# Latent attention: row sums of the probabilities added up on GpSimd, one sum product per chunk, two banks for the values

**Profiler page.** The page is one execution under the profiler, slowest core; times in us unless marked ns, Lnnn a source line. Parts: engine busy times, 40 slices in busy tenths (PEclk is TensorE's granted clock), DMA queues, the critical chain, the costliest instruction groups (busy, mean ns, idle before and its releaser), DMA issues. The chain is left out here.

```text
span 2912.4 us, 30829 instructions
## 1 busy us (share of the span) xinstructions
PE 2312.7 (79%) x10172; PEld 1072.8 (37%) x10173; DVE 1422.2 (49%) x3159; ACT 643.1 (22%) x1118; POOL 757.8 (26%) x1105
## 2 busy tenths in 40 slices
PE   8999972886899998648999984468999843699980
PEld 3334331444344443214444441223333323344540
DVE  4987761333532212746566663834656514222226
ACT  2121210112002221113434432323333201002220
POOL 0010002331541113632333342711111102501215
PEclk9999986997899999869999997579999975799995
DMA  6002103225106775545434423130000046002225
GB/s 233 20 31 87 36 0 97 79 83 204 52 19 214 253 260 188 172 154 113 95 91 103 102 60 117 44 120 2 2 16 16 16 143 202 20 22 90 90 82 163
DMA packets 124336, 283.40 MB, mean 97 GB/s; under 512 B 20015, under 2 KB 44335, under 8 KB 117040
## 3 DMA queue, kind: packets, MB, share of 16 engines
q1 hardware_dynamic: 99264, 219.27, 23.6%
q0 software_dynamic: 20336, 54.08, 6.3%
q10 hardware_dynamic: 4608, 8.39, 0.8%
HBM read 209.16 MB, written 67.74 MB: 95 GB/s over the span
## 5 line engine op out<-in xcount | busy, mean ns | idle before, releaser
L1904 DVE CUSTOM_DVE_ANT_0 D_scores<-D_ps,D_mask 128x256 f32<-128x256 f32 (+1 forms) x512 | 174.1, 387 | 79.5 <-PE D_ps L1800 76.2
L1651 POOL TENSOR_SCALAR_AFFINE_SELECT D_probs<-D_probs 128x256 f32<-128x256 f32 x256 | 106.4, 421 | 296.1 <-ACT D_probs L1709 295.8
L1709 ACT ACTIVATE D_probs<-D_ps 128x512 f32<-128x512 f32 (+1 forms) x256 | 125.3, 542 | 156.7 <-PE D_ps L1822 156.6
L2684 DVE TENSOR_REDUCE F_neg_max<-F_ps 128x4 f32<-128x2048 f32 (+1 forms) x64 | 94.0, 1490 | 128.2 <-PE F_ps L2579 128.1
L1181 PE MATMUL C_ps<-C_down_shared,C_hs 128*128 128x512 f32 x256 | 123.9, 633 | 38.0 <-DVE C_hs L1345 23.8
L3186 PE MATMUL G_ps<-G_gate_up,G_xgT 128*128 x304 | 139.3, 602 | 0.0
L1169 PE MATMUL C_ps<-C_xT,C_up_shared 128*128 128x512 f32 x256 | 119.5, 606 | 4.6 <-issue 4.6
L1169 PE MATMUL C_ps<-C_xT,C_gate_shared 128*128 128x512 f32 x256 | 116.6, 595 | 3.0 <-issue 2.2
L297 PE MATMUL A_ps<-A_wo,A_h 128*128 128x512 f32 x160 | 87.0, 695 | 34.7 <-DVE A_h L407 34.7
L2409 POOL TENSOR_SCALAR_AFFINE_SELECT F_probs<-F_probs 128x512 f32<-128x512 f32 x64 | 42.6, 677 | 265.1 <-ACT F_probs L2480 265.1
L2480 ACT ACTIVATE F_probs<-F_ps 128x1536 f32<-128x1536 f32 (+1 forms) x48 | 76.4, 1592 | 154.0 <-PE F_ps L2595 154.0
(11 more groups left out here) (421 smaller groups left out, 4709.8 us busy)
## 6 DMA issues: line engine op xcount, KB each, us to landing
C_ring<-moe_experts_dram SPq DMA_DIRECT2D x32, 1536.0 KB, 7.5
qk_parts<-D_parts SPq DMA_DIRECT2D x32, 384.0 KB, 2.5
choice_rows<-G_y SPq DMA_DIRECT2D x38, 256.0 KB, 2.0
A_c<-ctx_dram SPq DMA_DIRECT2D x8, 1024.0 KB, 9.0
slot_rows<-C_y ACTq DMA_DIRECT2D x32, 256.0 KB, 7.4
D_q_stack<-qk_parts SPq DMA_DIRECT2D x16, 384.0 KB, 4.8
D_k_stack<-qk_parts SPq DMA_DIRECT2D x16, 384.0 KB, 7.7
B_res<-B_xg SPq DMA_DIRECT2D x20, 256.0 KB, 2.3
```

The costliest lines, as they stand in the source:

```text
L1651: last = nc.gpsimd.affine_select(now[:, :, 0:P], now[:, :, 0:P], [[0, 2], [1, P]], ALU.is_ge, 0.0, base=0, channel_multiplier=-1)
L1709: nc.scalar.activation(probs[at % 2][:, 2 * pair:2 * pair + 2, 0:w], ps[:, 4 + unit % 3, :].rearrange("p (h q) -> p h q", h=2)[:, :, 0:w], ...
L1904: last = nc.vector.tensor_tensor_reduce(scores[:, u % 2, h, first:256], ps[:, 2 + u % 2, h * 256 + first:(h + 1) * 256], mask32[:, 0, 0, f ...
L2684: last = nc.vector.tensor_reduce(neg_max[n % 2][:, :, t], ps[:, 0:GROUP, at:at + w], AX_X, ALU.max, negate=True)
```

**Old kernel.**

- time of three runs, median: 2909.86 us
- the profiled execution's own time, and its span: 2914.14 us, 2912.4 us
- TensorE, VectorE, ScalarE, GpSimd busy over the span: 79%, 49%, 22%, 26%
- the latent attention in the trace: about 1905 to 2370 us
- TensorE busy in 2060 to 2160, 2160 to 2260, 2260 to 2346 us: 96.77 of 100, 97.09 of 100, 69.64 of 86 us
- GpSimd busy in 2160 to 2260 us: 15.93 of 100 us
- a GpSimd product of two 128x512 f32 tiles (line 2403): 1.27 us
- VectorE's reciprocal of 128x512 (line 2696), the product behind it (line 2697): 3.35 us, 0.69 us

**Task.**

```python
scores = jnp.einsum('bqhd,bkhd->bhqk', q, k) * scale
causal = jnp.tril(jnp.ones((s, s), dtype=bool))
scores = jnp.where(causal[None, None], scores, jnp.finfo(scores.dtype).min)
probs = jax.nn.softmax(scores, axis=-1)
out = jnp.einsum('bhqk,bkhd->bqhd', probs, v).reshape(b, s, H)
return out @ o_w
```

**Change tried.** GpSimd adds the probabilities of the key blocks up in a new tile `added`: after the second unit's cut a copy of 128 queries and an addition of 384, after the third unit's cut two additions of 128 and 256 queries, each for four heads. TensorE makes the sums of a chunk with one product of `ones32` and `added`, as a job in banks 6 and 7, placed behind the product of the first unit of the next chunk. The reciprocal and the division follow that job. The products with the values alternate between banks 4 and 5 by chunk.

```diff
@@ -2218,7 +2218,7 @@
 
     CHUNKS = B * GROUP
     FIRST, LAST, SLOTS = -3, CHUNKS, 6
-    TURN_M = 7
+    TURN_M, SUMS = 7, 3
     ROOM = (1.55, 1.55, 0.5, 0.5)
     SEEN = (((3, 0, 512),), ((2, 0, 384),), ((0, 256, 128), (1, 0, 256)))
     KEYS = (((0, 0, 512),), ((1, 0, 384),), ((3, 256, 128), (2, 0, 256)))
@@ -2271,6 +2271,12 @@
                 now.append(pieces.pop(0))
             if at == TURN_M and 0 <= i + 1 < CHUNKS:
                 now.append(("turn_m", i + 1, 0))
+            if at == SUMS and 1 <= i < CHUNKS:
+                while pieces and pieces[0][2]:
+                    now.append(pieces.pop(0))
+                now.append(("sums", i - 1, 0))
+            if at == 0 and i == CHUNKS:
+                now.insert(0, ("sums", i - 1, 0))
             pieces_at[i, at] = now
             order += [(kind, n) for kind, n, k in now if k == 0]
             done_at[(i - FIRST) * 2 * SLOTS + at] = [(kind, n) for kind, n, k in now if k == pieces_of(kind, n) - 1]
@@ -2315,7 +2321,7 @@
         m_hi, m_mid, m_lo, m_rest = (sb(n, [4 * GROUP, P], t) for n, t in (("m_hi", BF16), ("m_mid", BF16), ("m_lo", BF16), ("m_rest", F32)))
         m_rows = [sb(f"m_rows{j}", [P, S], BF16) for j in (0, 1)]
         probs = [sb(f"probs{u}", [P, GROUP, WIDTH[u]]) for u in range(3)]
-        rden, oT = sb("rden", [P, S]), [sb(f"oT{j}", [P, GROUP, S]) for j in (0, 1)]
+        added, rden, oT = sb("added", [P, GROUP, S]), sb("rden", [P, S]), [sb(f"oT{j}", [P, GROUP, S]) for j in (0, 1)]
         mean_sq, rms, power = sb("mean_sq", [P, 4]), sb("rms", [P, 4]), sb("power", [P, 4])
         ps = ctx.enter_context(nc.psum_tensor("F_ps", [P, 8, 512], F32))
 
@@ -2333,9 +2339,11 @@
             "scores_ready", "max_ready", "max_turned", "m_hi_ready", "m_rest_ready", "m_mid_ready", "m_lo_ready"))
         scoresT_ready, exp_ready, cut_ready, probs_read, pv_in_psum, oT_ready = (sem(n) for n in (
             "scoresT_ready", "exp_ready", "cut_ready", "probs_read", "pv_in_psum", "oT_ready"))
+        first_added, all_added, sums_in_psum, rden_ready = (sem(n) for n in ("first_added", "all_added", "sums_in_psum", "rden_ready"))
         dve_step = sem("dve_step")
         evicted = {"turn_x": xT_ready, "low": low_ready, "rope": raw_ready, "turn": turned_taken, "nope": nope_ready,
-                   "values": v_ready, "out": summed, "turn_m": m_rest_ready}
+                   "values": v_ready, "out": summed, "turn_m": m_rest_ready,
+                   "sums": rden_ready}
 
         block = ctx.enter_context(nc.Block())
 
@@ -2408,6 +2416,26 @@
                     diagonal = probs[u][:, :, at:at + P]
                     last = nc.gpsimd.affine_select(diagonal, diagonal, [[0, GROUP], [1, P]], ALU.is_ge, 0.0, base=0, channel_multiplier=-1)
                 last.then_inc(cut_ready, 1)
+                if u:
+                    pool.wait_ge(cut_ready, 3 * n + u + 1)
+                    add_up(n, u)
+
+            def add_up(n, u):
+                if u == 1:
+
+                    if n:
+                        pool.wait_ge(sums_in_psum, n)
+                    nc.gpsimd.tensor_copy(added[:, :, 0:P], probs[0][:, :, 0:P]).then_inc(first_added, 1)
+                    nc.gpsimd.tensor_tensor(added[:, :, P:S], probs[0][:, :, P:S], probs[1][:], ALU.add).then_inc(first_added, 1)
+                else:
+                    for j, (kb, at, w) in enumerate(reversed(KEYS[2])):
+
+                        if j:
+                            pool.wait_ge(all_added, 2 * n + 1)
+                        else:
+                            pool.wait_ge(first_added, 2 * (n + 1))
+                        nc.gpsimd.tensor_tensor(added[:, :, kb * P:S], added[:, :, kb * P:S], probs[2][:, :, at:at + w],
+                                                ALU.add).then_inc(all_added, 1)
 
             inverse_root(0)
             for i in range(FIRST, LAST + 1):
@@ -2475,8 +2503,10 @@
                 if n and u < 2:
 
                     act.wait_ge(probs_read, 2 * n + u - 1)
+                    act.wait_ge(first_added, 2 * n)
                 elif n:
                     act.wait_ge(pv_in_psum, n)
+                    act.wait_ge(all_added, 2 * n)
                 nc.scalar.activation(probs[u][:], ps[:, 0:GROUP, 0:WIDTH[u]], ACT.Exp, scale=1.0 / np.sqrt(HD)).then_inc(exp_ready, 1)
 
             act.wait_ge(ln1_in, 16)
@@ -2552,6 +2582,12 @@
                     last = nc.tensor.matmul(bank, oT[b % 2][:, k, t * P:(t + 1) * P], wo[:, k, :], start=(k == 0), stop=(k == KD - 1))
                     if k == KD - 1:
                         last.then_inc(out_ready, 1)
+                elif kind == "sums":
+                    pe.wait_ge(all_added, 2 * (n + 1))
+                    for r in range(GROUP):
+                        last = nc.tensor.matmul(bank[r * ROWS:(r + 1) * ROWS, :], ones32[:], added[:, r, :], start=True, stop=True,
+                                                skip_group_check=True)
+                    last.then_inc(sums_in_psum, 1)
                 else:
                     pe.wait_ge(max_ready, 3 * n + 3)
                     nc.tensor.transpose(bank[0:4 * GROUP, 0:P], neg_max[n % 2][:].rearrange("p r t -> p (r t)"), ident[:]
@@ -2601,17 +2637,14 @@
                 pe.wait_ge(cut_ready, 3 * n + u + 1)
                 if u == 0:
                     pe.wait_ge(v_ready, 4 * (b + 1))
-                    if n:
-
-                        pe.wait_ge(oT_ready, n)
+                    if n >= 2:
+
+                        pe.wait_ge(oT_ready, n - 1)
                 for kb, at, w in KEYS[u]:
                     for r in range(GROUP):
                         head = (c * GROUP + r) * HD
-                        nc.tensor.matmul(ps[r * ROWS:(r + 1) * ROWS, 4, kb * P:S], v[b % 2][:, kb, head:head + HD],
+                        last = nc.tensor.matmul(ps[r * ROWS:(r + 1) * ROWS, 4 + n % 2, kb * P:S], v[b % 2][:, kb, head:head + HD],
                                          probs[u][:, r, at:at + w], start=(u == 0), stop=True, skip_group_check=True)
-                    for r in range(GROUP):
-                        last = nc.tensor.matmul(ps[r * ROWS:(r + 1) * ROWS, 5, kb * P:S], ones32[:], probs[u][:, r, at:at + w],
-                                                start=(u == 0), stop=True, skip_group_check=True)
                 last.then_inc(pv_in_psum if u == 2 else probs_read, 1)
 
             pe.wait_ge(ident_in, 16)
@@ -2692,9 +2725,14 @@
 
             def keep_oT(n):
                 b, c = divmod(n, GROUP)
+                dve.wait_ge(sums_in_psum, n + 1)
+                if n:
+
+                    dve.wait_ge(oT_ready, n)
+                nc.vector.reciprocal(rden[:], bank_of("sums", n)).then_inc(rden_ready, 1)
+                dve.wait_ge(rden_ready, n + 1)
                 dve.wait_ge(pv_in_psum, n + 1)
-                steps.after(nc.vector.reciprocal(rden[:], ps[:, 5, :]))
-                nc.vector.tensor_tensor(oT[b % 2][:, c, :], ps[:, 4, :], rden[:], ALU.mult).then_inc(oT_ready, 1)
+                nc.vector.tensor_tensor(oT[b % 2][:, c, :], ps[:, 4 + n % 2, :], rden[:], ALU.mult).then_inc(oT_ready, 1)
 
             def add(n):
                 b, t = divmod(n, 4)
@@ -2708,8 +2746,6 @@
             for i in range(FIRST, LAST + 1):
                 for s in range(SLOTS):
                     unit = unit_in(i, s)
-                    if s == 0 and 0 <= i - 1 < CHUNKS:
-                        keep_oT(i - 1)
                     for at in (2 * s, 2 * s + 1):
                         for kind, n in done(i, at, 1, "nope"):
                             join(n)
@@ -2718,11 +2754,13 @@
                                 dve.wait_ge(mask_in, 16)
                                 nc.vector.tensor_copy(mask[:], mask32[:]).then_inc(presets, 1)
                             maximum(*unit[1:])
-                        for kind, n in done(i, at, 0, "turn", "out", "turn_m"):
+                        for kind, n in done(i, at, 0, "turn", "out", "turn_m", "sums"):
                             if kind == "turn":
                                 rotate(n)
                             elif kind == "out":
                                 add(n)
+                            elif kind == "sums":
+                                keep_oT(n)
                             else:
                                 rest_and_low_maxima(n)
                         ahead = (i + 1) // GROUP + 1
```

**Forecast.** The prediction took TensorE to bound the kernel where the change acts: 17 us saved in chunks, 9 us lost in five rotating chunks and 3 us at the end, -5 us in sum, giving 2904 us, range 2892 to 2914 us.

**Effect.** Run time went up by 2.1%.

The changed kernel took 2972.26 us (median of 10 runs, 2960.29 to 2984.51), the kernel before 2910.4 us on the same chip: a ratio of 1.0209, with a 95% interval of 1.0187 to 1.0232. By that ratio it is slower by 61 us, where 5 us less were forecast; the range ended at 2914 us.

What follows compares the result with a forecast made beforehand.

Steps and rivals of the forecast that it cites:

- TensorE bounds the stretch: From 2160 to 2260 us TensorE, busy 97.09 of 100 us, sets the time; removed sum products save 1.45 us per chunk, 23 us.
- GpSimd's additions fit in its idle time: GpSimd's added work, some 7.5 us a chunk at 1.27 us per 512 elements, fits its idle time except at the end.
- the way to the other side: GpSimd's additions slow VectorE's SBUF operations; rotating chunks lose 4 us each, 2917 us; slower by over 0.2% had chance 0.15.
- The reciprocal's new place costs 9 us in five chunks: In rotating chunks 3, 5, 7, 9 and 11 the mid-chunk reciprocal costs 1.3 to 2.4 us each, 9 us in all.
- a wait for its bank: In rotating chunks, query features two jobs behind the sums use the same banks, so TensorE waits for the reciprocal.
- a slide of the third unit's maximum by some 2 us: In rotating chunks, rotations, join and the maximum TensorE already waited for come some 2 us later, behind reciprocal and product.
- those that get shorter: Chunk 0 gets 2.4 us shorter, nine others 13 us together, the last about 1.5 us: 17 us in the sum.
- The tail loses 3 us: After the last chunk, about 4 us of additions and 1 us of product replace 2 us of products before the reciprocal.
- saving of 1.5 us: The last chunk gets about 1.5 us shorter, counted apart from the 3 us lost at the end.

**Why the prediction was wrong.**

The changed kernel took 2972.26 us where 2904 us were forecast, 2.09% more than the kernel before. The main cause: in the six chunks that rotate features, VectorE reaches the maximum of the third unit 5.6 to 7.3 us late. TensorE, whose list runs in a fixed order, stands still for it (2.9 to 3.2 us in four of the six) or already for the reciprocal ahead of it (3.0 us in the two others), and is then granted only 0.50 to 0.75 of full speed for the next 5 to 7 us. These chunks took 204.0 us instead of 154.4. Three parts of the change make VectorE late, and each hides behind the others. Undoing one alone gave back 26 us at most; with GpSimd's additions cut down and the sums formed and divided at the head of the next chunk, as before, where no jobs are drawn forward either, 48 us of the 61 came back (ratio 1.0045).

- **GpSimd's additions.** An operation of VectorE with two operands in SBUF did not go on while GpSimd added: the rotation's addition took 3.06 us instead of 1.19. With the sums at the head of the chunk, taking the additions out gave 30 us back (ratio 1.0149 to 1.0045); in the changed kernel as it stands it gave about 18 us, and with the jobs counted as spent nothing that can be measured (1.0121 to 1.0108).
- **The sums and the reciprocal in the middle of the chunk.** The reciprocal stands ahead of the rotation, and TensorE waits for it before it may use the bank of the sums again. With the additions cut down and the jobs counted, this place, with the pieces still drawn ahead of the sums, kept the kernel at 1.0108, 18 us over the kernel with the sums at the head and no additions.
- **The jobs drawn forward.** The loop that places the sums finishes a begun job ahead of them without counting its pieces as spent, so that later jobs move to earlier slots. With one line that counts them the kernel took 2949.17 us, 26 us less (ratio 1.0209 to 1.0121).

The nine chunks that rotate nothing took 222.8 us instead of 207.9. They took 213.3 us with the jobs counted, and 215.6 us with a copy in place of the reciprocal, each in one trace; their loss was not split up further.

The steps of the prediction one by one:

- *TensorE bounds the stretch, so 1.45 us less work per chunk are 23 us less, if nothing else waits.* This is the step that failed first. With just these products left out of the kernel before, the time did not change (ratio 0.9991, 0.997 to 1.0012, by the interval at most 9 us less). A share of 97% was read as a bound, but at the end of each unit TensorE needs a maximum or an exponential that comes in its own time, and the products filled the wait: without them the waits for the maxima in chunk 9 grew by 1.19 us. The Trainium skill says in "Trainium Kernel Development and Optimization", section Performance Expectations, that matmul busy time is a bad metric for how close a kernel is to roofline, because matmuls are pipelined. Here 9.55 of the 193.86 us that TensorE was busy in a stretch of 200 us could go without a gain, though what the rows show for it is the waits, not the pipelining.
- *GpSimd's additions fit in its idle time, at 1.27 us per 512 elements, 7.5 us a chunk.* The price was right: 0.61, 3.43 and 2.35 + 1.29 us, 7.7 us in all, and TensorE waited for them only once, for 2.4 us. But they took time from VectorE, and that was named only as the way to the other side, with a loss of 4 us for each rotating chunk and 2917 us. The mechanism was there; the price was too small: these chunks lost 8.3 us each on average, and cutting the additions down alone gave 3.6 us of it back (204.0 to 182.2 us for the six).
- *The reciprocal's new place costs 9 us in five chunks: a wait for its bank, and a slide of the third unit's maximum by some 2 us.* The wait for the bank came where it was forecast, with 1.40 us in chunk 9. Of the slide there, 2.3 us came from the reciprocal, as forecast, but it was 5.6 us in all, as GpSimd's addition (1.9 us) and the join of the keys (1.3 us) came on top. There were six such chunks and not five: chunk 1 had been counted among those that get shorter, and went from 23.66 to 34.20 us.
- *Nothing was said of a falling clock.* Behind the wait of 2.94 us TensorE was granted 0.57 of full speed over 6.8 us, and work of 4.06 us took 6.83 us. With the additions cut down, and waits of up to 1.60 us in chunk 9, the clock there stayed at 1.00.
- *Nothing was said of the order of the other jobs.* The diff shows the loop that empties a begun job without adding to `spent`; that was passed over.
- *The tail loses 3 us.* This came out near: from the last chunk's first exponential to the last addition of the output it was 40.1 us and is 42.7 us. That stretch holds the last chunk too, whose saving of 1.5 us had been counted apart.

What is left open: the 13 us that remain with the sums at the head and no additions. In the trace three chunks with few other jobs or none (2, 12 and 13) lost 9.1 us, with waits of about 2 us for the division, but no run took these waits away. The price of the lower clock was read from rows, not from a run of its own.

**What to carry to other kernels.**

Before counting removed work as time, leave it out of the old kernel and see what it waits for: work that lies in the shadow of a wait brings nothing when it goes. When work goes to an idle engine, ask which running engine it can hold up, and at what moment of the other's chain it lands. When several delays end at the same wait, undo them together as well as alone: here a reciprocal made five times shorter gave nothing back that could be measured, as the next delay stood behind it.

**What was not expected of the hardware.**

Operations of VectorE that read two operands from SBUF were held until GpSimd's whole addition had ended: 3.06 us instead of 1.19 for the rotation's addition, and 4.92 us instead of 1.41 for two joins in the run with the sums at the head, each ending 0.55 us after GpSimd's. With the additions cut down the rotation's addition took 0.69 us. An operation that reads one operand from PSUM took 0.68 us beside the same addition, and 0.69 us before. The Trainium skill tells this in "SBUF — State Buffer", section Who interferes with whom: a VectorE instruction with two inputs in SBUF and a GpSimd instruction that reads SBUF exclude each other for a whole instruction, and the later one fully blocks. The trace agrees: with the addition cut into quarters the two joins took 2.88 us instead of 4.58, and GpSimd's four quarters 5.18 us instead of 3.87.

A wait of 2.94 us of a TensorE that had been busy at 1.00 was followed by 6.8 us at a mean granted clock of 0.57, most of it at 1.2 GHz, and one of 3.03 us by 5.4 us at 0.50. The lower clock came near shorter waits too: in chunk 12 of the kernel before, with waits of 1.97 and 1.55 us, the stretches from 2262 to 2270 us and from 2270 to 2275 us were granted 0.79 and 0.75, and a product with the values that took 1.06 us in chunk 9 took 1.61 us.
